# Two completion counters instead of three for the expert gather of a MoE block

## The chip, the cores and the metric

The kernel runs on one core of one Trainium2 chip. The metric is the device time of one execution in microseconds; lower is better. Engines are named as in the profile: PE (TensorE), DVE (VectorE), ACT (ScalarE), POOL (GpSimd), SP (SyncE, which here only issues DMAs). HBM is the chip's memory, SBUF the core's.

## The reference

Input x is 4 x 1024 tokens of 128 features. What is computed:

```
x = x + attention(layernorm(x))          # 16 heads of 8, l2-normed q and k, no softmax
h = layernorm(x)
e, s   = argmax(h @ router_w.T)          # one of 16 experts for each token, s = its logit
hidden = h * sigmoid(s)
routed = (up * silu(gate)) @ down[e]     # gate, up = hidden @ gate_up[e]
shared = (silu(h @ sg.T) * (h @ su.T)) @ sd.T
out    = x + shared + routed
```

## The kernel before, in words

The 4096 tokens are 32 tiles (NT) of 128 tokens; four tiles are a chunk, so there are 8 chunks (NQ), and Q is 4. Tokens lie on the 128 partitions. Every engine has a hand-written program order, and all ordering between engines and DMAs is by semaphores. A DMA adds 16 to its semaphore when its data has landed.

In the first half the attention, the second layernorm and the routing are computed chunk by chunk. POOL scatters the normalised rows of each tile (scatter, L327 to L333, 32 indirect DMAs `x_slots<-h_rows,pos`) to a table in HBM that is sorted by expert. Two semaphores, `scat[t % 2]`, count these: scatter t first waits until scatter t-2 has landed, so two are in flight at most. Between scatters POOL has other work (scale_heads L308, hT_lo L318, count L325).

Then SP loads 48 slots of 128 sorted rows (12 groups g of 4), PE, ACT and DVE compute the experts on them, ACT copies each group's result to `yg` (L518) and SP stores it in `y_slots` in HBM (L249). The shared expert (gate_up_shared, L1176 to L1178; silu_shared on ACT, L491; act_shared on DVE, L821; down_shared, L1198) has 32 steps. Steps 0 to 13 lie before and between the expert groups; the last 18 run after the last expert group.

When all 12 groups are stored, POOL brings the rows back to token order (L399 to L407): it waits for the four `y_st` semaphores and for the indices `y_row`, and issues 32 indirect DMAs, one for each tile, `h_rows<-y_slots,y_row` (L405). Each gathers 128 rows of 512 bytes (64 KB) from HBM to SBUF. Three semaphores, `back[t % 3]`, count them: gather t first waits until gather t-3 has landed.

On DVE, `add_experts(c)` (L829 to L834) waits for the gathers of the tiles up to 4c+3, then for `add_shared(c)` (L827), and adds the gathered rows of the chunk to `xres`, one operation of 128x512 (L834); its `fin` releases the store of the chunk to `out`, by SP for even chunks (L259) and by ACT for odd ones (L680), the latter behind the last `silu_shared` in ACT's order. DVE's order of the end is: act_shared(17), act_shared(18), add_experts(0), act_shared(19), act_shared(20), add_shared(4), act_shared(21), add_experts(1), act_shared(22 to 24), add_shared(5), add_experts(2), act_shared(25 to 28), add_experts(3), add_shared(6), act_shared(29 to 31), add_experts(4), add_shared(7), add_experts(5), add_experts(6), add_experts(7). The gathers are POOL's last work, and nothing follows them there.

Of the kernel before, what the change touches and what calls it, by code (L numbers as in the profile page):

```python
# [17 lines left out]
def build_block(nc, S, x, x_t, w_in, b_in, Wo, bo, m_col_in, router_t, gate_up, down, shared_gate, shared_up,  # L18
                shared_down, out):

    _, NT, D = x.shape
    HEADS = 16
    HD = D // HEADS
    _, E, F2 = gate_up.shape
    F = F2 // 2
    SF = shared_gate.shape[1]
    T = NT * P
    Q = 4  # L30
# [22 lines left out]
    with ExitStack() as ctx:  # L53
# [3 lines left out]
        def sem(name):  # L57
            return ctx.enter_context(nc.semaphore(name))
# [137 lines left out]
        aT_mm, aT_sb, e_dn_mm, yg_rdy = sem("aT_mm"), sem("aT_sb"), sem("e_dn_mm"), sem("yg_rdy")  # L196
        y_st = [sem(f"y_st{i}") for i in range(YRING)]
        y_row_rdy = sem("y_row_rdy")
        back = [sem("back0"), sem("back1"), sem("back2")]
        fin, out_st = sem("fin"), sem("out_st")  # L200

        block = ctx.enter_context(nc.Block())
# [12 lines left out]
        def slot_values(which, g, engine, top):  # L215
            _, vals = nc.values_load_multi_w_load_instructions(
                table_cols[0:1, which * SLOTS + g * Q:which * SLOTS + g * Q + Q], engines=(engine,), min_val=0,
                max_val=top, skip_runtime_bounds_check_because="VectorE made them of counts and ranks in range")
            return vals
# [43 lines left out]
        def _(pool):  # L263
# [136 lines left out]
                pool.wait_ge(stored, 16 * NG // YRING)  # L400
            pool.wait_ge(y_row_rdy, 1)
            for t in range(NT):
                if t >= 3:
                    pool.wait_ge(back[t % 3], 16 * (t // 3))
                g.indirect_dma_start(out=h_rows[:, t, 0:D], out_offset=None, in_=y_slots,  # L405
                                     in_offset=bass.IndirectOffsetOnAxis(ap=y_row[:, t:t + 1], axis=0)
                                     ).then_inc(back[t % 3], 16)  # L407

        @block.scalar
        def _(act):  # L410
# [272 lines left out]
        def _(dve):  # L683
# [143 lines left out]
                v.tensor_tensor(r, Y_BANK[c][:].rearrange("p (j d) -> p j d", d=D), r, ALU.add).then_inc(y_free, 1)  # L827

            def add_experts(c):  # L829
                for turn, landed in enumerate(back):  # L830
                    dve.wait_ge(landed, 16 * len(range(turn, Q * (c + 1), 3)))
                dve.wait_ge(y_free, c + 1)
                r = xres[:, Q * c:Q * c + Q, :]
                v.tensor_tensor(r, r, h_rows[:, Q * c:Q * c + Q, 0:D], ALU.add).then_inc(fin, 1)  # L834
# [211 lines left out]
            act_shared(17)  # L1046
            act_shared(18)
            add_experts(0)
            act_shared(19)
            act_shared(20)  # L1050
            add_shared(4)
            act_shared(21)
            add_experts(1)
            act_shared(22)
            act_shared(23)
            act_shared(24)
            add_shared(5)
            add_experts(2)
            act_shared(25)
            act_shared(26)  # L1060
# [406 lines left out]
```

## Time and profile before

| | us |
|---|---|
| median of 3 runs | 233.3 |
| lowest, highest of the 3 | 233.19, 235.19 |
| the profiled execution's own time | 235.19 |
| span in its profile, first to last instruction | 233.2 |
| around the span (235.19 - 233.2) | 1.99 |

Busy in the span: PE 203.3 us (87%), DVE 153.4 (66%), ACT 107.4 (46%), POOL 94.4 (40%). The times of single instructions come from the profiled execution, which is the slowest of the three. For an indirect DMA the profile has two times: POOL's busy time, which is that of issuing it, and the time "DMA to landing", counted from the start of that instruction to its semaphore.

### The profile page before, as it was taken

What the parts mean: (1) busy time and instruction counts of PE and PEld (TensorE: products, weight loads), DVE (VectorE), ACT (ScalarE), POOL (GpSimd) and SP (SyncE); (2) the same over time, 40 slices, a digit from 0 to 9 for tenths busy, and PEclk for the clock granted to TensorE, in tenths of its full rate; (3) what the DMA queues carried; (4) which work ended last, traced back from release to release, by engine and by line L of the source; (5) the groups of instructions that cost most, each with busy time, mean ns of one, the idle gap of its engine ahead of it and who ended that gap; (6) DMA issues with size and microseconds to landing.
All of it is one profiled execution on the core that took longest, in us unless ns stands there. A gap on an engine that the chain in (4) does not pass through costs nothing.

```text
span 233.2 us, 3750 instructions
## 1 busy us (share of the span) xinstructions
PE 203.3 (87%) x1126; PEld 164.9 (71%) x1126; DVE 153.4 (66%) x480; ACT 107.4 (46%) x236; POOL 94.4 (40%) x122
## 2 busy tenths in 40 slices
PE   0985599989999799859999999999999999999940
PEld 0422466856767686549989989899998988888830
DVE  3499967799999993674486668766374234452551
ACT  3423543766576976654122456665554322222210
POOL 5001503439577787576640000000000077776770
PEclk9999859999999979655599999999999999999996
DMA  5999980001011011000114454463133313223164
GB/s 162 334 402 162 266 343 3 0 1 47 0 37 35 23 34 37 23 23 24 45 48 89 105 114 106 110 165 90 48 90 90 93 45 90 56 58 91 45 198 141
DMA packets 22278, 22.57 MB, mean 97 GB/s; under 512 B 2802, under 2 KB 17396, under 8 KB 22004
## 3 DMA queue, kind: packets, MB, share of 16 engines
q1 hardware_dynamic: 19056, 16.75, 25.9%
q0 software_dynamic: 2048, 4.21, 6.8%
q10 hardware_dynamic: 1156, 1.39, 1.7%
q8 instruction: 9, 0.15, 0.3%
q14 instruction: 9, 0.07, 0.1%
HBM read 13.93 MB, written 8.41 MB: 96 GB/s over the span
## 4 chain that ended last, share of the span: by engine, by line
PE 44%; DVE 19%; POOL 13%; DMA 8%; ACT 8%; issue 7%; SPq 1%; POOLq 0%; DVEq 0%; ACTq 0%
POOL h_rows L405 12%; PE quad_banks L1221 9%; PE bank L1198 6%; PE bank L1240 5%; DVE qkv L731 4%; DMA h_rows<-y_slots,y_row 3%; DVE st L694 3%; DMA xres<-L_attn_x 3%; ACT h_rows L447 3%; PE bank L1229 2%; PE quad_banks L1176 2%; PE bank L1210 2%; PE quad_banks L1094 2%; PE quad_banks L1178 2%; PE quad_banks L1177 2%
## 5 line engine op out<-in xcount | busy, mean ns | idle before, releaser
L405 POOL DMA_INDIRECT h_rows<-y_slots,y_row x32 | 30.9, 966 | 76.3 <-DMA y_slots<-yg 66.0
L821 DVE TENSOR_TENSOR s_act<-quad_banks,sg_act 128x512 f32<-128x512 f32 x32 | 22.1, 691 | 34.3 <-ACT sg_act L491 31.8
L491 ACT ACTIVATE sg_act<-quad_banks 128x512 f32<-128x512 f32 x32 | 19.1, 597 | 52.3 <-PE quad_banks L1178 52.3
L332 POOL DMA_INDIRECT x_slots<-h_rows,pos x32 | 31.3, 979 | 17.4 <-DVE pos L782 9.8
L1198 PEld LDWEIGHTS bank<-sdT,s_act 128*128 128x128 f32 x256 | 34.6, 202 | 2.8 <-DVE s_act L821 0.7
L1198 PE MATMUL bank<-sdT,s_act 128*128 128x128 f32 x256 | 35.8, 287 | 0.5 <-DVE s_act L821 0.5
L1094 PE MATMUL quad_banks<-w_c,xT 128*128 128x384 f32 x64 | 27.6, 567 | 4.7 <-DVE qkv L731 4.1
L308 POOL TENSOR_TENSOR qkv<-qkv,rn 128x512 f32<-128x512 f32 x16 | 16.9, 1077 | 34.0 <-DVE rn L744 33.9
L1094 PEld LDWEIGHTS quad_banks<-w_c,xT 128*128 128x128 f32 x64 | 12.7, 217 | 15.1 <-issue 5.2
L1221 PE MATMUL quad_banks<-w_gu,xgT 128*128 x96 | 22.9, 382 | 0.0
L510 ACT ACTIVATE eg_act<-quad_banks,esc 128x128 f32<-128x128 f32 x48 | 13.7, 368 | 12.4 <-PE quad_banks L1221 12.4
L1221 PEld LDWEIGHTS quad_banks<-w_gu,xgT 128*128 128x128 f32 x96 | 17.3, 190 | 2.1 <-issue 0.2
L694 DVE BATCH_NORM_STATS2 st<-xres 128x6 f32<-128x128 f32 x64 | 13.7, 275 | 7.6 <-ACT xres L441 4.3
L731 DVE SCALAR_TENSOR_TENSOR qkv<-quad_banks,rs,b_qkv 128x384 f32<-128x384 f32 x32 | 17.9, 601 | 0.0
L856 DVE SCALAR_TENSOR_TENSOR e_act<-quad_banks,esc,eg_act 128x128 f32<-128x128 f32 x48 | 13.5, 344 | 5.2 <-ACT eg_act L510 5.1
L1176 PE MATMUL quad_banks<-hT,sgT 128*128 128x512 f32 x32 | 15.8, 493 | 0.0
L447 ACT ACTIVATE h_rows<-xres,nm,rs 128x128 f32<-128x128 f32 x32 | 13.2, 484 | 5.1 <-DVE nm L717 5.1
L1103 PE MATMUL bank<-qkv 128*128 128x128 f32 x64 | 9.9, 303 | 4.3 <-POOL qkv L308 4.3
L1178 PE MATMUL quad_banks<-hT,sgT 128*128 128x512 f32 x32 | 13.2, 412 | 0.0
L1177 PE MATMUL quad_banks<-hT,suT 128*128 128x512 f32 x32 | 13.2, 412 | 0.0
L1176 PE MATMUL quad_banks<-hT,suT 128*128 128x512 f32 x32 | 13.1, 408 | 0.0
L1177 PE MATMUL quad_banks<-hT,sgT 128*128 128x512 f32 x32 | 13.0, 408 | 0.0
(144 smaller groups left out, 385.5 us busy)
## 6 DMA issues: line engine op xcount, KB each, us to landing
xg<-x_slots SPq DMA_DIRECT2D x48, 64.5 KB, 2.0
y_slots<-yg SPq DMA_DIRECT2D x12, 256.0 KB, 2.3
xT<-x_t SPq DMA_DIRECT2D x8, 256.0 KB, 6.8
xres<-L_attn_x SPq DMA_DIRECT2D x8, 256.0 KB, 7.0
w_gu<-gate_up SPq DMA_DIRECT2D x1, 2048.0 KB, 14.3
x_slots<-zeros SPq DMA_DIRECT2D x1, 1032.0 KB, 16.5
w_dn<-down SPq DMA_DIRECT2D x1, 1024.0 KB, 16.2
out<-xres SPq DMA_DIRECT2D x4, 256.0 KB, 2.8
```

What stands on the lines that cost most here:

```text
L332: g.indirect_dma_start(out=x_slots, out_offset=bass.IndirectOffsetOnAxis(ap=pos[:, t:t + 1], axis=0), in_=h_rows[:, t, :], in_offset=None) ...
L405: g.indirect_dma_start(out=h_rows[:, t, 0:D], out_offset=None, in_=y_slots, in_offset=bass.IndirectOffsetOnAxis(ap=y_row[:, t:t + 1], axis ...
L447: last = a.activation(h_rows[:, t, 0:D], xres[:, t, :], ACT.Identity, bias=nm2[:, t:t + 1], scale=rs2[:, t:t + 1])
L491: a.activation(sg_act[:, n % 2], pair[:, 2 * (n % 2)], ACT.Silu).then_inc(s_silu, 1)
L694: last = v.bn_stats(st[:, t, :], xres[:, t, :])
L731: last = v.scalar_tensor_tensor(out=qkv[:, c % QRING, j, :], in0=pair[:, j, 0:QKV], scalar=rs1[:, t:t + 1], in1=b_qkv[:], op0=ALU.mult, op ...
L821: v.tensor_tensor(s_act[:, n % 2], pair[:, 2 * (n % 2) + 1], sg_act[:, n % 2], ALU.mult).then_inc(s_act_rdy, 1)
L1094: last = te.matmul(pair[:, j, 0:QKV], xT[:, P * (Q * c + j):P * (Q * c + j + 1)], w_c[:], start=True, stop=True)
L1176: te.matmul(to, lhs[:, 0], rhs[:, 0], start=True, stop=False)
L1177: te.matmul(to, lhs[:, 0], rhs[:, 1], start=False, stop=False)
L1198: last = te.matmul(Y_BANK[c][:, here], s_act[:, n % 2, here], sdT[:, D * k:D * k + D], start=(k == 0 and j == 0), stop=(k == KC - 1 and j ...
L1221: mm = te.matmul(gate_up_banks(g % 2)[:, j, :], xgT[:, g % 2, P * j:P * j + P], gu_cols[:, bass.ds(held[g][j] * 2, F2)], start=True, stop= ...
```

## The change

The gathers are counted by two semaphores in place of three. Gather t waits for gather t-2 (for t of 2 and more) where it waited for gather t-3 (for t of 3 and more). `add_experts(c)` waits for two semaphores, each at 16 * 2 * (c + 1), where it waited for three at their own counts; it asks for the same gathers as before. Indices, sizes, the number and order of the gathers and of all other instructions are the same.

```diff
-        back = [sem("back0"), sem("back1"), sem("back2")]
+        back = [sem("back0"), sem("back1")]
...
             for t in range(NT):
-                if t >= 3:
-                    pool.wait_ge(back[t % 3], 16 * (t // 3))
+                if t >= 2:
+                    pool.wait_ge(back[t % 2], 16 * (t // 2))
                 g.indirect_dma_start(out=h_rows[:, t, 0:D], out_offset=None, in_=y_slots,
                                      in_offset=bass.IndirectOffsetOnAxis(ap=y_row[:, t:t + 1], axis=0)
-                                     ).then_inc(back[t % 3], 16)
+                                     ).then_inc(back[t % 2], 16)
...
             def add_experts(c):
-                for turn, landed in enumerate(back):
-                    dve.wait_ge(landed, 16 * len(range(turn, Q * (c + 1), 3)))
+                for landed in back:
+                    dve.wait_ge(landed, 16 * (Q // 2) * (c + 1))
```

## Rows read from the trace of the kernel before

**Rows 1.** The page, part 4 (the chain that ended last, by engine).
```profile
PE 44%; DVE 19%; POOL 13%; DMA 8%; ACT 8%; issue 7%; SPq 1%; POOLq 0%; DVEq 0%; ACTq 0%
```

**Rows 2.** The chain of waits, 176 to 195 us: start, duration, what.
```profile
180.63 1.13 PE bank L1240 x8
181.76 0.02 issue
181.78 0.59 ACT yg L518
182.38 0.02 issue
182.40 2.81 DMA y_slots<-yg
...
185.36 0.76 issue
186.12 0.98 POOL h_rows L405
```

**Rows 3.** Timeline of POOL, 185 us to the end: start, busy, [idle before, releaser].
```profile
187.40 0.95 POOL L405 DMA_INDIRECT h_rows<-y_slots,y_row  x1 [0.30 <-issue]
188.66 0.94 POOL L405 DMA_INDIRECT h_rows<-y_slots,y_row  x1 [0.30 <-issue]
...
193.65 1.42 POOL L405 DMA_INDIRECT h_rows<-y_slots,y_row  x1 [0.30 <-issue]
195.37 0.94 POOL L405 DMA_INDIRECT h_rows<-y_slots,y_row  x1 [0.30 <-issue]
...
211.61 0.94 POOL L405 DMA_INDIRECT h_rows<-y_slots,y_row  x1 [0.30 <-issue]
213.71 0.94 POOL L405 DMA_INDIRECT h_rows<-y_slots,y_row  x1 [1.16 <-DMA h_rows<-y_slots,y_row]
...
226.35 0.98 POOL L405 DMA_INDIRECT h_rows<-y_slots,y_row  x1 [0.30 <-issue]
```

**Rows 4.** The chain of waits, 205 us to the end.
```profile
209.11 4.34 DMA h_rows<-y_slots,y_row
213.45 0.26 issue
...
226.35 3.66 DMA h_rows<-y_slots,y_row
230.01 0.04 DVEq L832
```

**Rows 5.** The tile y_row, whole run: landing of all 32 gathers.
```profile
DMA to landing us min/median/max: 2.5/2.6/4.3
```

**Rows 6.** The tile y_row, 186 to 187.3 us (the first gather).
```profile
L405 POOL DMA_INDIRECT h_rows<-y_slots,y_row x1: 979/979/979, 186.1 to 186.1; - x1
...
DMA to landing us min/median/max: 2.6/2.6/2.6
```

**Rows 7.** Timeline of POOL, 109 to 114 us: the scatters on two semaphores.
```profile
109.26 0.98 POOL L332 DMA_INDIRECT x_slots<-h_rows,pos  x1 [0.30 <-DVE pos L782]
110.55 0.96 POOL L332 DMA_INDIRECT x_slots<-h_rows,pos  x1 [0.30 <-issue]
111.83 0.96 POOL L332 DMA_INDIRECT x_slots<-h_rows,pos  x1 [0.33 <-DMA x_slots<-h_rows,pos]
113.10 0.96 POOL L332 DMA_INDIRECT x_slots<-h_rows,pos  x1 [0.30 <-DMA x_slots<-h_rows,pos]
```

**Rows 8.** The tile pos, 109.2 to 114 us: landing of those four scatters.
```profile
DMA to landing us min/median/max: 2.3/2.3/2.3
```

**Rows 9.** The tile y_row, 193.7 to 194 us (the seventh gather).
```profile
DMA to landing us min/median/max: 3.6/3.6/3.6
```

**Rows 10.** The tile y_row, 222.4 to 227.4 us (the last four gathers).
```profile
DMA to landing us min/median/max: 2.9/3.1/3.7
```

**Rows 11.** Timeline of DVE, 192 us to the end.
```profile
193.57 0.68 DVE L834 TENSOR_TENSOR xres<-xres,h_rows 128x512 f32<-128x512 f32 x1
...
200.43 0.68 DVE L834 TENSOR_TENSOR xres<-xres,h_rows 128x512 f32<-128x512 f32 x1
...
224.63 0.69 DVE L827 TENSOR_TENSOR xres<-bank,xres 128x512 f32<-128x512 f32 x1 [0.65 <-PE bank L1198]
```

## The prediction, made before the result was known

> **What bounds the kernel now.** I read the page's chain first: PE has 44% of it, DVE 19%, POOL 13% [rows 1]. A share over the whole span says little of a change that touches only the end, so the next view is the chain by time. It shows a change of hands: up to 182.40 us it runs through PE and one copy on ACT, then through the store of the last expert group (2.81 us), and 0.76 us later the first gather starts at 186.12 [rows 2]. From there the reader is to see nothing but gathers, to 226.35, then one landing of 3.66 us and one DVE addition [rows 3, 4]. So the last 47 us (186.12 to 233.2) are set by the row of 32 gathers. The shared expert runs beside it and is out of the way before: its last addition, on DVE, starts at 224.63, while the last gather lands at 226.35 + 3.66 = 230.01 [rows 11, 4].
>
> Inside the row of gathers the pitch is 1.25 us (187.40 to 188.66 and so on): 0.94 us of POOL's own time and 0.30 us put down to "issue" [rows 3]. "Issue" means that no wait for a landing shows there. Only one gather of 32 waited for one: that at 213.71 waited for the one that had started at 209.11 and took 4.34 us to land [rows 3, 4]. The gathers are thus bound by POOL's rate of issue, and the wait for t-3 passes, since a gather lands 2.6 us (median) after its start [rows 5] and the one three later comes up 3 x 1.25 = 3.75 us after it.
>
> **The change, step by step.** Nothing before 186.12 is touched. What changes is the cover: from 3.75 us to 2 x 1.25 = 2.50 us. The landing takes 2.5 to 2.6 us where nothing disturbs it [rows 5]; I take 2.55. To this comes the time from landing to the next start when POOL is waiting: 213.45 to 213.71, so 0.26 us [rows 4]. Gather t can start 2.55 + 0.26 = 2.81 us after gather t-2, in place of 2.50. The gap looks small (0.31 us) but comes once in each pair: t waits, t+1 follows 1.25 later and finds its own predecessor just landed, t+2 waits again. Pitch 1.405 us.
>
> First to last gather: 31 pitches are one step of 1.25 and 15 pairs, 1.25 + 15 x 2.81 = 43.4 us. Undisturbed it was 31 x 1.25 = 38.8; in the profiled execution it was 226.35 - 186.12 = 40.2, since the gather at 193.65 kept POOL 0.47 us longer (1.42 for 0.95) and the wait at 213.71 cost 0.86 more than the usual 0.30 [rows 3].
>
> The kernel has the same pattern already: the scatters are on two semaphores. Four back to back start at 109.26, 110.55, 111.83 and 113.10, the last two released by a landing, where a landing takes 2.3 us [rows 7, 8]: 2.3 + 0.26 = 2.56 for a pair, and the row says 2.57 and 2.55. So the model holds in this trace, and what is new is only that a gather lands a quarter of a microsecond later than a scatter.
>
> Bounds of the pair: if a gather under two semaphores landed as those scatters did, 2.56, so +0.06 on each of 15 pairs, 0.9 us in all; if every one landed like the median of the last four, 3.1 [rows 10], 3.36, so +0.86 on each, 12.9 us. I take 2.81, as 2.5/2.6 is the minimum and the median of all 32 and the first gather, with none ahead of it, took 2.6 too [rows 5, 6]. A value below zero would need a gather that lands faster when fewer are in flight; that row speaks against it, and it stands as a rival.
>
> **Long landings.** With three semaphores a landing up to 3.75 - 0.26 = 3.49 us is hidden; with two every excess over 2.24 shows. The profiled execution has landings of 3.6 [rows 9], 4.3 [rows 5] and 2.9 to 3.7 for the last four [rows 10]. Over 2.55 these are 1.0, 1.8 and, for the two pairs at the end, about 0.4 (from the 2.9) and 0.8 (the middle two of the last four add up to 2 x 3.1 = 6.2, so beside a 2.9 stands a 3.3). All of them stand near stores of `out`, which go on. The last two belong to the stores at the end, so I count their 1.2 in full, and of the other 2.8 half: 2.6 us. Bounds: 0 and 4.0. The last gather's own landing, 3.66 before, should come down, since the chunks before the last are then stored well ahead of it: 2.9, so -0.8 (bounds 0 and -1.1).
>
> **DVE and the rest.** `add_experts` waits once less, eight times; only the last is on the path, and its wait is a piece of 0.04 us [rows 4]: nothing. What queues behind these waits on DVE is act_shared, and behind that PE. add_experts(0) runs at 193.57 [rows 11] and needs gather 3, which then starts at 186.12 + 2.81 + 1.25 = 190.18 and lands at 192.7: 0.8 us to spare. add_experts(1) runs at 200.43 [rows 11] and needs gather 7, which lands at 186.12 + 3 x 2.81 + 1.25 + 2.55 = 198.4, or 199.4 after one long landing: 1.0 to spare. The later ones have more. If one did wait, PE's part would move by it, and that ends at 224.63 + 0.69, over 5 us ahead of the new last gather. Nothing. After the last landing the same addition and store follow.
>
> **Sum.** Last start: 186.12 + 43.4 + 2.6 = 232.1, 5.8 later than 226.35; less 0.8 on the last landing: +5.0. On the profiled execution's own 235.19 (span 233.2 and 1.99 around it) this is 240.2. That execution lies 1.9 above the median of the runs, 233.3. Its own hiccups (0.47 + 0.86, and 1.1 in the last landing) are 2.4, which is about this distance; an undisturbed run would go up by 43.4 - 38.8 = 4.6 from some 233. Both ways give the median: 240.2 - 1.9 = 238.3, and 233.3 + 4.6 = 237.9 before any hiccup. I take **238.3**, +2.1%.
>
> **The rivals.**
> (a) The landing is hidden after all, no change. It needs a gather to land within 2.50 - 0.26 = 2.24 us. For it: the four scatters miss that by under 0.1 us and lose almost nothing [rows 7, 8]. Against it: the minimum over 32 gathers is 2.5 [rows 5]. Time: 233.3 + 0.0 to 0.9, so 233.3 to 234.2. The Trainium skill has a fit that leads here ("DMA: Bandwidth & Descriptors", section "Anatomy of one DMA — SWDGE (gpsimd) path"): 2.0 us and the bytes at 436 GB/s, for these 64 KB an estimate of 2.15 us. By that figure no gather would wait and the sum would be 0. The trace has 2.6 in its place. The same section holds that completion is slowest when the target is HBM; here the scatters, whose target is HBM, land in 2.3, and the gathers to SBUF in 2.6, so this trace goes the other way.
> (b) Faster. Fewer gathers in flight crowd each other less, at the 16 DMA engines, near the stores of `out`. Place: each landing; price: the three hiccups go, -2.4 on the profiled execution, of which the median has perhaps half; it decides once the normal landing is under 2.24 too, for else 15 pairs cost more than it brings. For it: the 4.34 landing stood with two more gathers behind it [rows 4]. Against: the lone first one took 2.6 [rows 6]. Time 232.1.
> (c) Much slower: with two in flight, the long landings feed on themselves, and the pairs go at the 3.1 of the last four [rows 10]: 233.3 + (3.36 x 15 + 1.25 - 38.8) = 246.2; half the pairs so: about 242.
> (d) add_experts holds up act_shared, PE drops back and the shared expert ends last. It would have to lose over 5 us on waits that have 0.8 to spare or more; time about 239, and not told apart from the forecast by time alone.
>
> **How the numbers follow.** Forecast 0.82, (d) 0.02, (a) 0.07, (b) 0.03, (c) 0.06. About 1% (2.3 us) is what a measurement of this kernel can tell from no change. Slower by over 1% is the forecast, (c) and (d): 0.90. Within 1%: (a) and two thirds of (b), whose 232.1 is 0.5% below: 0.09. Faster by over 1%, if (b) brings the whole 2.4: 0.01. Range: low end, no long landing at all and a pair of 2.76 (landing 2.5): 42.65 is 3.9 over 38.8, so 237.2, or against the profiled execution 42.65 - 40.2 - 1.1 = +1.3, so 236.5 on its own time and 234.6 by the median. Midway, 235.9. High end, all long landings and a pair of 2.86 (landing 2.6): 44.15 + 4.0 - 40.2 = +7.9, 243.1 and less 1.9: 241.2. This leaves out (a), (b) and most of (c).
>
> **What would show it.** In the profile after, POOL's row of gathers should go in pairs: a start released by "DMA h_rows<-y_slots,y_row" with 0.5 to 0.7 us idle ahead of it, then one at 1.25; about 15 such waits where there was one, a pitch of 1.40 to 1.50 and last start at 230 to 233. The median landing should stay 2.5 to 2.6, DVE's last addition of the shared expert at 224.6, and everything before 186 as it was. The forecast is wrong if the idle ahead of the gathers stays 0.30 (rival a), if the landings shorten (b), or if they are long throughout (c).

## The result, and the profile after

| | before | after |
|---|---|---|
| median | 233.25 us (4 runs, 232.16 to 235.19) | 240.02 us (4 runs, 238.86 to 242.48) |
| ratio, 95% interval | | 1.027 [1.021, 1.034] |
| span of the profiled execution | 233.2 | 238.7 |

The kernel became slower by 2.7%. By the medians of the table it is 6.8 us, or 2.9%, as the ratio leaves out the run of 242.48 us, over 1.5% above the fastest, and takes in further runs of the kernel after. Forecast were 238.3 us and a range from 235.9 to 241.2.

The chain of the page, by engine, has turned over (compare [rows 1]): POOL 13% and DMA 8% before, now

```profile
PE 27%; DMA 25%; DVE 23%; issue 8%; ACT 7%; SPq 5%; POOL 3%; POOLq 0%; DVEq 0%; ACTq 0%
```

The other engines' shares moved too, as the chain takes another way through the first half; what counts here is that POOL's part is now DMA. The timeline of POOL after shows why (compare [rows 3]): start, busy, and in brackets the idle time ahead and what ended it.

```profile
185.22 0.98 POOL L405 DMA_INDIRECT h_rows<-y_slots,y_row  x1 [65.45 <-DMA y_slots<-yg]
186.51 0.96 POOL L405 DMA_INDIRECT h_rows<-y_slots,y_row  x1 [0.31 <-issue]
188.02 0.94 POOL L405 DMA_INDIRECT h_rows<-y_slots,y_row  x1 [0.55 <-DMA h_rows<-y_slots,y_row]
189.29 0.94 POOL L405 DMA_INDIRECT h_rows<-y_slots,y_row  x1 [0.33 <-DMA h_rows<-y_slots,y_row]
190.84 0.95 POOL L405 DMA_INDIRECT h_rows<-y_slots,y_row  x1 [0.61 <-DMA h_rows<-y_slots,y_row]
...
206.68 1.43 POOL L405 DMA_INDIRECT h_rows<-y_slots,y_row  x1 [0.30 <-DMA h_rows<-y_slots,y_row]
...
224.26 1.20 POOL L405 DMA_INDIRECT h_rows<-y_slots,y_row  x1 [1.53 <-DMA h_rows<-y_slots,y_row]
...
232.22 0.94 POOL L405 DMA_INDIRECT h_rows<-y_slots,y_row  x1 [0.70 <-DMA h_rows<-y_slots,y_row]
```

POOL does the same work (0.94 us a gather), but the idle time ahead of most gathers is now ended by a landing. From 186.51 to 189.29 is 2.78 us, a pair as forecast (2.81). First to last gather: 232.22 - 185.22 = 47.0 us, where it was 40.2. The tile y_row sums it up: first what ended POOL's idle time (us, times), at the end the landings of all 32 (compare [rows 5]).

```profile
  DMA y_slots<-yg: 65.5, 1
  DMA h_rows<-y_slots,y_row: 14.7, 25
  issue: 1.8, 6
...
DMA to landing us min/median/max: 2.5/2.6/3.7
```

The chain of waits of the last 20 us (start, duration, what; compare [rows 4]) is landing, 0.26, landing, 0.26, and the long landings stand in it at full length:

```profile
217.49 0.26 issue
217.74 2.53 DMA h_rows<-y_slots,y_row
220.28 0.26 issue
220.54 3.46 DMA h_rows<-y_slots,y_row
224.00 0.26 issue
224.26 3.24 DMA h_rows<-y_slots,y_row
...
232.22 2.51 DMA h_rows<-y_slots,y_row
```

The account of the span: the first gather started 0.9 earlier (185.22 for 186.12), the row took 6.8 more, the last landing 1.15 less (2.51 for 3.66), and after the last addition 0.8 more (3.9 us from its start to the end of the span, for 3.1). Together +5.5 = 238.7 - 233.2. The first of these is not of the change: between executions of unchanged first halves the first gather started anywhere from 182.3 to 186.1 us. Nor is the last: the run without waits between gathers, below, also has 3.8 us there. The last two nearly cancel. From the start of the last gather to the end of the span it is 6.85 us before and 6.48 after, and 6.4 to 6.6 in every other profile in which the stores keep their place. DVE's last addition of the shared expert still comes early (223.35, compare [rows 11]).

### The profile page after: what moved, and what is told of

Its sections match the earlier page's. It is cut to its first block, busy times and chain, and to the rows that moved or that the text cites. A ratio compares the mean times of both kernels' runs of the same rounds, so it can differ in the third digit from the quotient of the medians.

```text
span 238.7 us, 3742 instructions
## 1 busy us (share of the span) xinstructions
PE 198.3 (83%) x1126; PEld 160.1 (67%) x1126; DVE 153.4 (64%) x480; ACT 107.4 (45%) x236; POOL 95.2 (40%) x122
## 4 chain that ended last, share of the span: by engine, by line
PE 27%; DMA 25%; DVE 23%; issue 8%; ACT 7%; SPq 5%; POOL 3%; POOLq 0%; DVEq 0%; ACTq 0%
DMA h_rows<-y_slots,y_row 16%; PE quad_banks L1221 6%; DVE qkv L731 5%; PE bank L1240 4%; SPq L245 4%; DVE st L694 3%; DMA xres<-L_attn_x 3%; ACT h_rows L447 3%; DMA x_slots<-h_rows,pos 3%; DVE ss L739 2%; POOL h_rows L405 2%; PE bank L1229 2%; DVE rn L744 2%; DVE far L765 2%; PE bank L1198 2%
## 5 line engine op out<-in xcount | busy, mean ns | idle before, releaser
L405 POOL DMA_INDIRECT h_rows<-y_slots,y_row x32 | 31.4, 982 | 82.0 <-DMA y_slots<-yg 65.5
L1198 PEld LDWEIGHTS bank<-sdT,s_act 128*128 128x128 f32 x256 | 33.4, 196 | 2.8 <-DVE s_act L821 0.7
L1198 PE MATMUL bank<-sdT,s_act 128*128 128x128 f32 x256 | 34.7, 281 | 0.5 <-DVE s_act L821 0.5
L1094 PE MATMUL quad_banks<-w_c,xT 128*128 128x384 f32 x64 | 26.3, 541 | 6.0 <-DVE qkv L731 5.5
L1094 PEld LDWEIGHTS quad_banks<-w_c,xT 128*128 128x128 f32 x64 | 12.0, 207 | 16.2 <-issue 6.2
L1177 PE MATMUL quad_banks<-hT,suT 128*128 128x512 f32 x32 | 13.2, 411 | 0.0
L1178 PE MATMUL quad_banks<-hT,suT 128*128 128x512 f32 x32 | 13.1, 408 | 0.0
L1176 PE MATMUL quad_banks<-hT,suT 128*128 128x512 f32 x32 | 13.0, 407 | 0.0
## 6 DMA issues: line engine op xcount, KB each, us to landing
w_gu<-gate_up SPq DMA_DIRECT2D x1, 2048.0 KB, 14.2
```

Source lines behind the costliest of these rows:

```text
L1094: last = te.matmul(pair[:, j, 0:QKV], xT[:, P * (Q * c + j):P * (Q * c + j + 1)], w_c[:], start=True, stop=True)
L1176: te.matmul(to, lhs[:, 0], rhs[:, 0], start=True, stop=False)
L1177: te.matmul(to, lhs[:, 0], rhs[:, 1], start=False, stop=False)
L1178: return te.matmul(to, lhs[:, 1], rhs[:, 0], start=False, stop=True)
L1198: last = te.matmul(Y_BANK[c][:, here], s_act[:, n % 2, here], sdT[:, D * k:D * k + D], start=(k == 0 and j == 0), stop=(k == KC - 1 and j ...
```

## The experiments

All kernels change only the tail; where a landing is named it is from a gather's start. "Row" is the time from the start of the first gather to that of the last: 40.2 us before, 47.0 after.

**Depth or number of semaphores.** Four semaphores, two gathers in flight:

```diff
-        back = [sem("back0"), sem("back1")]
+        back = [sem(f"back{i}") for i in range(4)]
...
                 if t >= 2:
-                    pool.wait_ge(back[t % 2], 16 * (t // 2))
+                    pool.wait_ge(back[(t - 2) % 4], 16 * ((t - 2) // 4 + 1))
...
-                                     ).then_inc(back[t % 2], 16)
+                                     ).then_inc(back[t % 4], 16)
```

> Four semaphores, but gather t still waits for gather t-2. Theory (what costs is that only two gathers are in flight, a landing of 2.55 us and 0.26 us against a cover of 2.50): the time stays that of the changed kernel, 239 to 241 us, with 20 to 28 gathers released by a landing, 14 to 15 us idle before them. Rival (it is the number of semaphores, or the waits on them on POOL and DVE): back to 232 to 234 us, as there are more semaphores than in the kernel before.

Measured: 238.83 us (4 runs), just below the 239 that I expected at the least, against 232.47 for the kernel before on the same chip, 1.029 [1.024, 1.034]; row 45.8 us, 26 gathers released by a landing, 14.2 us idle. It is the depth. More semaphores give nothing back, and neither do waits on POOL or DVE cost anything that shows.

**One in flight**, the same edit with one semaphore and `t - 1`:

> One semaphore, gather t waits for gather t-1. Theory: every pitch is landing and 0.26 us, 2.81 us, so 31 x 2.81 = 87.1 us from the first gather to the last, where the changed kernel has 47.0: +40, about 279 to 281 us; 31 waits of 1.9 us idle. Rival (fewer in flight land sooner, say 2.3 as the scatters): 31 x 2.56 = 79.4 us, 272 us. Rival (long landings grow as fewer are in flight): over 285 us.

Measured: 285.15 us (one run), row 92.6. The time is above what the theory gave (279 to 281), and just where the rival of growing landings put it (over 285). The median landing had not grown, though (the tile y_row, landings of all 32):

```profile
DMA to landing us min/median/max: 2.4/2.5/4.1
```

92.6 / 31 = 2.99 a gather, less 0.26 makes a mean landing of 2.73. The sum had taken the median of a lopsided distribution. In this kernel every gather starts at a landing, so what lengthens one stands out. In the chain of waits, two of the long ones among usual ones, and the longest:

```profile
204.12 2.60 DMA h_rows<-y_slots,y_row
206.72 0.26 issue
206.98 2.85 DMA h_rows<-y_slots,y_row
...
215.80 2.58 DMA h_rows<-y_slots,y_row
218.38 0.26 issue
218.64 3.45 DMA h_rows<-y_slots,y_row
...
236.53 4.11 DMA h_rows<-y_slots,y_row
```

The first two, and five more, are the gathers that start 0.23 us after an add_experts of DVE, as both are released by the same landing. At 218.64 that chunk's store of out is issued too (219.12), at 206.98 none is.

**Four in flight**, the same edit with `t - 4`:

> Four semaphores, gather t waits for gather t-4, a cover of 5.0 us. Theory: no gather waits, first to last 31 x 1.25 = 38.8 us and at most 0.5 for a slow issue; 232 to 233.3 us, within 1% of the kernel before and on its fast side. Rival (more in flight crowd each other): median landing over 2.7 us, and over 234 us.

Measured: 232.37 us (10 runs), 0.999 [0.994, 1.003]; row 39.4 us (at most 39.3 was expected), no gather waits for a landing, median landing 2.5, longest 3.5. So a cover of 3.75 us was enough but for the one wait of the kernel before, about 0.8 us in the row, which the median time does not show.

**The stores of out held back**, two in flight:

```diff
-                sp.wait_ge(fin, c + 1)
+                sp.wait_ge(fin, NQ)
...
-                act.wait_ge(fin, c + 1)
+                act.wait_ge(fin, NQ)
```

> The changed kernel, with all eight stores of out held back until the last addition. Theory (the landings of 3 to 4 us among the gathers are those near a store of out): no landing over 3.0 us, 43.2 to 43.8 us from the first gather to the last where the changed kernel has 47.0. The stores then stand at the end: last addition done at about 231.9 us, 2.1 MB at 350 to 400 GB/s and 2 us, so 239 to 242 us in all. Rival (the long landings come from elsewhere, the shared expert's traffic or the gathers themselves): first to last stays 46 to 48 us, and the whole is 243 to 246 us.

Measured: 242.14 us (one run; 239 to 242 was expected), row 229.69 - 185.94 = 43.75 us, and this for the landings:

```profile
DMA to landing us min/median/max: 2.4/2.5/3.0
```

43.4 was the undisturbed sum of the prediction. So nearly all of the 3.6 us by which the changed kernel's row exceeds it is gone in this run. It is not all of the stores, though: in the changed kernel three gathers were also held up on POOL by an addition of DVE (1.40 us at 199.26, 1.43 at 206.68, 1.20 at 224.26), and here, by the times at which they happened to start, none was (0.99 us at most). This run does not tell the two causes apart; the runs below do. The two landings that stay at 2.9 and 3.0 (gathers of 205.37 and 222.43) are dealt with below.

**An operation of POOL between the gathers**, to fill the cover (lines without a sign are unchanged):

```diff
+        pad = sb("pad", [P, NT, E])
...
                 if t >= 2:
                     pool.wait_ge(back[t % 2], 16 * (t // 2))
+                g.tensor_tensor(pad[:, t], seen[:, 0], seen[:, 0], ALU.add)
                 g.indirect_dma_start(...)
```

> The changed kernel (gather t waits for t-2) with a small POOL addition, 128x16, ahead of each gather; nothing reads its result. Where one such operation stands between two scatters of the kernel before, the pitch grows by 0.14 us. Theory (only landing plus 0.26 less the issue of two gathers shows): the cover grows from 2.50 to 2.78 us a pair and the pair still takes 2.8, so the operations cost nearly nothing: first to last gather 45 to 47.5 us where it was 47.0, fewer than 25 waits and under 8 us idle on them. Rival (the wait adds a fixed time to each gather, whatever POOL does beside it): +4.3 us, 51 us.

> The kernel before (gather t waits for t-3) with the same operation ahead of each gather. Theory: the row is bound by POOL's issue, so all 32 show in full: first to last 40.2 + 31 x 0.14 = 44.5 us (43 to 46), and the difference to the two semaphores with the same operation falls from 6.8 us to 0 to 2.5. Rival (the three in flight have slack of their own): 40 to 41 us.

Measured: with two in flight 241.67 us and a row of 48.7, outside what I expected (45 to 47.5) and short of the rival's 51; with three in flight 237.99 us and a row of 43.6, as expected. The difference of the rows is 5.1 and not 0 to 2.5. The timeline of POOL (two in flight) shows the mistake: the operation stands behind the wait, so it does not use the idle time, it follows it.

```profile
203.78 0.22 POOL L406 TENSOR_TENSOR pad<-seen 128x16 f32<-128x16 f32 x1
204.16 0.96 POOL L407 DMA_INDIRECT h_rows<-y_slots,y_row  x1 [0.16 <-issue]
205.68 0.22 POOL L406 TENSOR_TENSOR pad<-seen 128x16 f32<-128x16 f32 x1 [0.55 <-DMA h_rows<-y_slots,y_row]
206.04 0.97 POOL L407 DMA_INDIRECT h_rows<-y_slots,y_row  x1
```

Landing, 0.22 us of addition, then the gather: the operation is in the chain. So it was put ahead of the wait, with the rest the same:

> Two in flight, the 128x16 POOL addition now ahead of the wait and not behind it, so that it can fill the idle time before a landing. Theory: a pair of gathers still takes 2.8 us, 15 pairs and a step of 1.39 with the long landings of that kind of run, 44.5 to 47.5 us from the first gather to the last (47.0 in the changed kernel without it, 48.7 with the operation behind the wait, 43.6 with three in flight and the operation). Rival (any work of POOL adds to the row, wherever it stands): 48 to 51 us.

Measured: 238.37 us (one run), row 229.88 - 184.82 = 45.1, seven gathers released by a landing with 3.1 us idle. The 32 additions are hidden: the row is no longer than in the other runs with two in flight (43.75, 45.8 and 47.0), while with three in flight they cost 3.4 us (43.6 for 40.2). The difference between two and three in flight is down to 1.5 us. What the change costs is that part of the landing which POOL has no work for.

**What lengthens a landing.** Two runs with one in flight take the suspects apart. First the DVE addition with one input in PSUM, which keeps its place and size:

```diff
-                v.tensor_tensor(r, r, h_rows[:, Q * c:Q * c + Q, 0:D], ALU.add).then_inc(fin, 1)
+                v.tensor_tensor(r, bank[3][:].rearrange("p (j d) -> p j d", d=D), r, ALU.add).then_inc(fin, 1)
```

> One gather in flight, as in the run before with 92.6 us from first to last gather; add_experts adds a PSUM bank in place of the gathered rows, an operation of the same size at the same place that reads one input of SBUF and not two (the routed part is left out of the output). Theory (a gather that starts inside a DVE addition of two SBUF inputs is held on POOL until it is over, +0.33 us in seven places): no gather over 1.0 us of POOL time, and first to last shorter by 7 x 0.33 = 2.3 us, 90.0 to 90.6. Rival (the store of out or the semaphores at that place slow POOL): seven gathers of 1.27 us remain, 92.6.

Measured: 283.8 us, row 274.04 - 183.83 = 90.2. The timelines of DVE and POOL at the place without a store, first with two SBUF inputs:

```profile
206.75 0.69 DVE L834 TENSOR_TENSOR xres<-xres,h_rows 128x512 f32<-128x512 f32 x1 [6.56 <-DMA h_rows<-y_slots,y_row]
...
206.98 1.27 POOL L405 DMA_INDIRECT h_rows<-y_slots,y_row  x1 [1.92 <-DMA h_rows<-y_slots,y_row]
```

and with one in PSUM:

```profile
206.48 0.69 DVE L834 TENSOR_TENSOR xres<-bank,xres 128x512 f32<-128x512 f32 x1 [6.56 <-DMA h_rows<-y_slots,y_row]
...
206.71 0.94 POOL L405 DMA_INDIRECT h_rows<-y_slots,y_row  x1 [1.77 <-DMA h_rows<-y_slots,y_row]
```

The gather's start lies 0.23 us inside the addition in both; only the first is held up, by 0.33 us, and the landing goes from 2.9 to 2.6. The longest gather on POOL is 0.98 us in this run, so the cause of the hold is shown. That the row shrank by 2.4 us where 2.3 was expected is luck. The seven landings together are only 1.1 us shorter. Where no store stands beside the gather the landing gained 0.3 and 0.5 us, but at the five places with a store it hardly gained, since the store lengthens it with or without the hold. Another 1.6 us came from the place of the 4.11 us landing, where this run has a usual one. The two places in its chain:

```profile
218.24 3.32 DMA h_rows<-y_slots,y_row
...
235.80 2.48 DMA h_rows<-y_slots,y_row
```

Then the stores held back by the edit shown above, one in flight, with the addition of two SBUF inputs:

> One gather in flight, all stores of out after the last addition. Theory (a store of out that starts 0.3 to 0.7 us after a gather, or just ahead of it, lengthens its landing by 0.4 to 0.6 us beside the 0.33 of DVE, by 1.5 where two stores do): the seven gathers keep their 1.27 us on POOL, landings at those places fall from 3.2 to 3.5 to 2.85, the one of 4.1 to 2.55, first to last 92.6 - 5 x 0.5 - 1.5 = 88.6 us. Rival (stores do nothing to landings): 92.6.

Measured: 287.69 us, row 89.6, 3.0 less than 92.6 and not 4.0. The seven gathers keep their 1.27 us. The one of 218.87 (218.64 above) lands in 2.85 in place of 3.45: the store had cost it 0.6. Over the five places with a store the mean gain is 0.5.

```profile
218.60 0.26 issue
218.87 2.85 DMA h_rows<-y_slots,y_row
```

The landing of 4.1 did not go, as I expected, to 2.55, but to 3.6, with no store near. Something else lengthens a gather there. A hint comes from the run with two in flight and the stores held back. In the profile's list of DMA queues the gathers are q0, the stores are q1 (from SP) and q10 (from ACT), and q8 and q14, named instruction, fetch program. For 205.4 to 208.3 us that run has:

```profile
q0 software_dynamic: 67, 0.14, 19.5%
q8 instruction: 1, 0.02, 2.1%
```

and for 222.5 to 225.3 us:

```profile
q0 software_dynamic: 64, 0.13, 17.6%
q14 instruction: 1, 0.01, 1.1%
```

One fetch of program each, and these are the two places where that run has its landings of 2.9 and 3.0. The landing of 3.6 above has one beside it too. The 4.34 us landing of the kernel before had both, a store and a fetch. Its queues from 209.2 to 213.4 us:

```profile
q0 software_dynamic: 107, 0.24, 27.4%
q1 hardware_dynamic: 144, 0.26, 16.2%
q8 instruction: 1, 0.02, 2.1%
```

The store need not be part of it: in the run without waits between gathers, below, the gather of 201.07 landed in 4.1 us, and its queues from 201.07 to 205.17 us show a fetch and no packet of a store:

```profile
q0 software_dynamic: 96, 0.20, 17.5%
q8 instruction: 1, 0.02, 1.5%
```

That the fetch lengthens the landing is seen in what stands beside it, not tried: no run here moved or removed a fetch. And not every gather beside a fetch is slow: with one in flight, that of 212.85 had one in its landing time and took 2.69 us.

**The size of a gather**, two in flight, rows of 256 bytes:

```diff
-                g.indirect_dma_start(out=h_rows[:, t, 0:D], out_offset=None, in_=y_slots,
+                g.indirect_dma_start(out=h_rows[:, t, 0:D // 2], out_offset=None, in_=y_slots.rearrange("s (a d) -> (s a) d", a=2),
```

> Two in flight, each gather moves 128 rows of 256 bytes (32 KB) and not of 512; they come from the first half of the table, so half of the routed part is left out and the other half is of wrong rows. Theory (a landing is mostly a fixed time, not bytes): median landing 2.4 to 2.5 us, still over 2.24, 18 to 30 waits, first to last 43 to 46 us. Rival (bytes set it: 0.94 of issue and 1.6 of transfer, of which half goes): landing 1.75 us, no waits, 39 us, and the change would cost nothing with rows of this size.

Measured: 238.16 us, row 44.6, 22 waits with 11.8 us idle; the landings:

```profile
DMA to landing us min/median/max: 2.3/2.4/3.8
```

Half the bytes take 0.1 to 0.2 us off the landing. It is mostly a fixed time, and with half the data two in flight still make the row 44.6 us.

**No waits at all**, one semaphore for each chunk of four gathers:

```diff
-        back = [sem("back0"), sem("back1")]
+        back = [sem(f"back{i}") for i in range(NQ)]
...
-                if t >= 2:
-                    pool.wait_ge(back[t % 2], 16 * (t // 2))
...
-                                     ).then_inc(back[t % 2], 16)
+                                     ).then_inc(back[t // Q], 16)
...
-                for landed in back:
-                    dve.wait_ge(landed, 16 * (Q // 2) * (c + 1))
+                dve.wait_ge(back[c], 16 * Q)
```

> No wait between gathers at all: eight semaphores, one for the four gathers of a chunk, add_experts(c) waits for its own at 64. Theory (three in flight leave only single long landings to be seen, and the 0.30 us of issue is not of the wait): pitch 1.25, first to last 38.8 to 39.5 us, 232 to 233 us, the same as four in flight and within 1% of the kernel before. Rival (the waits are part of the 0.30 us): pitch 1.19 or less, first to last 37 us or less, 230 to 231 us. Rival (more in flight crowd each other): landings over 2.8 us and over 234 us.

Measured: 232.60 us (12 runs) against 232.60 for the kernel before (23 runs), 0.999 [0.996, 1.003]; row 221.35 - 182.29 = 39.1, idle ahead of each gather 0.30 as ever. The 0.30 us is not of the waits, and there is nothing to be had beyond three in flight. It is the simplest version, and as fast as the kernel before.

**The scatters on three semaphores**, on top of that (`scat[t % 3]`, waiting for t-3):

> As the run before, and the scatters of the first half on three semaphores, scatter t waiting for t-3. Theory (their five waits of 2.6 us in all stand on POOL, whose last scatters are ahead of the first load of slots, but PE has the shared expert to do meanwhile): within 0.5% of the run before. Rival (the last scatter's landing is on the path to the first expert group): 0.5 to 1 us less.

Measured: 231.84 us (12 runs), 0.997 [0.994, 1.001] against the same 232.60. It may be a little faster than the kernel before; these runs do not tell it from no change. I claim no version that beats both.

## Why the prediction was right, and where it was off

The measured 240.02 lies in the range (235.9 to 241.2) and the direction holds; +5.0 us was forecast and +6.8 came.

*The place.* That the last 47 us are set by the row of gathers was right: the row and the time moved together in every experiment that left the stores in their place, with depth 4 at 39.4 us and 232.4, depth 2 at 47.0 and 240, depth 1 at 92.6 and 285.

*The pair of 2.81 us.* Right. The 0.26 us after a landing came out at each wait in the chain, pairs without a long landing at 2.78 to 2.93 in the kernel after, and the row without stores at 43.75 for a forecast of 43.4. The number of waits was off: 25, not about 15. I had thought the second of a pair finds its predecessor just landed; it mostly comes up to 0.1 us short, and its idle time then reads 0.31 to 0.42, which costs the pair nothing since its sum is set by one landing.

*Long landings.* This is the term that was mis-sized: 2.6 us by the sum, 3.6 by the row (47.0 - 43.4), 2.4 in the run with four semaphores (45.8). Its cause was half named. I put all of it to the stores of out. The runs showed two causes: a store, 0.5 to 0.7 us; and a DVE addition of two SBUF inputs into which the gather starts, which holds it on POOL for up to 0.49 us. Where both meet, the landing is hardly longer than with the store alone. A third, not shown but by what stands beside it, is a fetch of program; the 4.34 us landing, which I put to the stores, may be mostly of this kind. The same 0.47 us I had booked as a slow issue at 193.65 [rows 3]: DVE's addition had started at 193.57 [rows 11].

*The last landing*: -0.8 forecast, -1.15 came. But I took what follows it for unchanged, and that grew by 0.8 us, so that only 0.4 us of it reached the time. *DVE's waits and add_experts*: nothing, as forecast; four semaphores on DVE cost nothing either, and DVE's shared-expert work ended well ahead of the last gather, as before (223.35).

*The median.* The step from the profiled execution to the median, by which I took 1.9 off, was the other miss. I put those 1.9 us to its own hiccups (2.4) and took them off the kernel after as well. But with two in flight the long landings stand in the chain in both profiles that differ in nothing else (3.6 us of the row with two semaphores, 2.4 with four), so the median has them too. And the 1.9 us were not hiccups alone: the profiled execution of the kernel before began its row at 186.12, the latest of all profiles here. The run with four in flight, 232.48 us and near its median, began at 184.72, so of the 2.7 us between the two 1.4 are of the first half. The other way, 233.3 + 4.6 = 237.9 with the 2.6 us of long landings on top, makes 240.5, near the 240.02 measured.

*The rivals.* (a), a hidden landing, fell: no gather landed within 2.24 us, not even one of 32 KB in 256-byte rows (2.3 at the least). The Trainium skill's fit ("DMA: Bandwidth & Descriptors", section "Anatomy of one DMA — SWDGE (gpsimd) path") gives an estimate of 2.15 us, and 0.08 us less for half the bytes; here it was 2.5 to 2.6, and 0.1 to 0.2 less: the shape agrees, the constant lies 0.4 us higher, and it is this constant that decides whether the change costs anything. (b), landings that shorten with fewer in flight, fell: the median was 2.5 to 2.6 at depths 1, 2, 3, 4 and without limit. (c), landings long throughout, fell for two in flight. (d) did not occur.

## What to carry to other kernels

In this kernel a wait on the transfer n back cost nothing but a rare long landing as long as n times the pitch of issue was longer than a landing plus the wake-up after it (3 x 1.25 against 2.55 + 0.26). Below that line (2 x 1.25) landings make up the chain. Compute the two numbers before saving a semaphore. Once the landings are in the chain, their mean counts and not their median, since nearly every long one shows. Work that is to hide a wait has to stand ahead of it in the engine's order; behind it, it makes the wait longer.

## What the runs showed of the hardware that I had not expected

A gather on POOL that starts while DVE adds two SBUF operands (128x512 f32, 0.69 us) is held: seven of seven took 1.27 us and not 0.94 in two runs with one in flight, and none did when one input was in PSUM. The earlier in the addition it starts, the longer it is held: 0.07 us in, 0.49 us (206.68, kernel after); 0.23 us in, 0.33; 0.30 us in, 0.26 (224.26, against the addition at 223.96). The two add up to 0.56 us each time, so the hold ends at a fixed point of the addition. The order matters: a gather that starts first is not held, as that at 192.21 us of the kernel after, 0.08 us ahead of the addition at 192.29, which took 0.94. The Trainium skill ("SBUF — State Buffer", section "🔬 SBUF: two separate sides") states such a lock between the two engines, held by whoever starts first. These runs agree for a gather that comes second. They do not show the other half: the addition at 192.29, behind a gather that had started first, took 0.68 us and was not held. Nearly at the same time it can go either way: in the run with four semaphores a gather at 227.04 us, 0.04 inside an addition, took its usual 0.94, and the addition took 0.76.

Landing times do not depend on how many gathers are in flight (median 2.5 to 2.6 us from one to unlimited), and hardly on their size (median 2.4 us for half the bytes).
